# A two-layer graph convolution with a mixture of experts: linears of layer 0 packed tighter, and the last store of its rows split in three

## The edit

The linears of layer 0 are put into a group up to six at a time, where it was up to four, and after every second matmul of the group (the third, fifth, seventh, ...), where it was every third. What a group can take is still bounded by the tiles whose sums are complete: by the kernel's plan groups 30 to 36 take six each, group 37 two, groups 38 and 39 one each, and three linears stand after the last group. Layer 1 keeps three in a group and every third matmul. The last seven tiles of layer 0's result (42 to 48) are stored in three transfers, of four tiles, two tiles and one, each as soon as its tiles are ready; the counts that others wait for grow by two transfers.

```diff
+        LINEARS, LINEAR_STEP = (6, 3), (2, 3)
...
-                most = 1 if layer == 1 and n == 0 else 2 if k in ends else 4 - layer
+                most = 1 if layer == 1 and n == 0 else 2 if k in ends else LINEARS[layer]
...
+        LAST_STORES = ((0, 4), (4, 2), (6, 1))
+
+        def stored(n, layer):
+
+            more = len(LAST_STORES) - 1 if layer == 1 and n == (NCH - 1) % 2 else 0
+            return 16 * (SLOT_CH[n] * (layer + 1) + more)
...
                 for c in range(NCH):
-                    sp.wait_ge(y_ready, CH * (c + 1))
-                    sp.dma_start(rows_of(y_tab[1], c), tile3(X[:, c * CH * D:(c + 1) * CH * D])).then_inc(y_stored[c % 2], 16)
+                    for t, m in LAST_STORES if c == NCH - 1 else ((0, CH),):
+                        t += CH * c
+                        sp.wait_ge(y_ready, t + m)
+                        sp.dma_start(y_tab[1][t * P:(t + m) * P, :].rearrange("(t p) d -> p t d", p=P),
+                                     tile3(X[:, t * D:(t + m) * D], m)).then_inc(y_stored[c % 2], 16)
...
                 for layer in range(2):
                     for n in range(2):
-                        pool.wait_ge(y_stored[n], 16 * SLOT_CH[n] * (layer + 1))
+                        pool.wait_ge(y_stored[n], stored(n, layer))
...
-                                if j % 3 == 2 and j // 3 < len(FINISH[layer][1][k]):
-                                    i = FINISH[layer][1][k][j // 3]
+                                at, step = j - 2, LINEAR_STEP[layer]
+                                if at >= 0 and at % step == 0 and at // step < len(FINISH[layer][1][k]):
+                                    i = FINISH[layer][1][k][at // step]
```

More of the change, by code:

```diff
@@ L470, in _ @@
                 for n in range(2):
-                    sp.wait_ge(y_stored[n], 32 * SLOT_CH[n])
+                    sp.wait_ge(y_stored[n], stored(n, 1))
                 load_x()
```

## What the kernel has to compute

```python
def gcn_conv(x, src, dst, w, W, b, n):
    xw = x @ W
    deg = jax.ops.segment_sum(w, dst, num_segments=n)
    dinv = jnp.where(deg > 0, jax.lax.rsqrt(deg), 0.0)
    norm = dinv[src] * w * dinv[dst]
    out = jax.ops.segment_sum(xw[src] * norm[:, None], dst, num_segments=n)
    return out + b
# x: (6250, 256) float32, 100000 edges sorted by dst, self loops added
out = relu(gcn_conv(layernorm(x), src, dst, w, W1, b1, n))
out = gcn_conv(out, src, dst, w, W2, b2, n)
out = relu(batchnorm(out) * gamma + beta + layernorm(x))
x = x + out
x = x + experts(layernorm(x))      # 8 experts, the two best of each row
```

## Where the time went without the edit

| | |
|---|---|
| median of 3 runs | 2427.58 us (2427.42 to 2430.82) |
| the profiled execution | 2432.78 us, span 2431.0 us |
| TensorE busy | 1910.6 us, 79% of the span |
| GpSimd busy | 1699.6 us, 70% |
| VectorE busy | 898.5 us, 37% |
| ScalarE busy | 426.4 us, 18% |
| mean granted clock of TensorE | 0.874 |
| longest idle time of GpSimd between two gathers of layers 0 and 1 | 25.02 us, up to 1106.75 us |

### Its profile

The page is one execution under the profiler, slowest core; times in us unless marked ns, Lnnn a source line. Parts: engine busy times, 40 slices in busy tenths (PEclk is TensorE's granted clock), DMA queues, the critical chain, the costliest instruction groups (busy, mean ns, idle before and its releaser), DMA issues.

```text
span 2431.0 us, 29957 instructions
## 1 busy us (share of the span) xinstructions
PE 1910.6 (79%) x8514; PEld 1353.7 (56%) x8515; DVE 898.5 (37%) x2676; ACT 426.4 (18%) x1140; POOL 1699.6 (70%) x1679
## 2 busy tenths in 40 slices
PE   1184306899999997777999999999973737999998
PEld 0172204565555555554555656555543727999997
DVE  7993200222222224333223233333237773333332
ACT  0801000000000001110000000000004663444443
POOL 1887777777777777765777777777767444666675
PEclk6556757999999999898999999999985558999999
DMA  9997103656565654445555555656562145888885
GB/s 318 340 325 231 31 0 115 197 184 208 182 209 182 195 171 120 135 120 182 174 184 188 182 191 175 194 173 191 170 211 97 61 142 136 211 213 206 212 211 127
DMA packets 264105, 431.16 MB, mean 177 GB/s; under 512 B 39376, under 2 KB 147599, under 8 KB 263855
## 3 DMA queue, kind: packets, MB, share of 16 engines
q1 hardware_dynamic: 181167, 253.79, 31.3%
q0 software_dynamic: 81088, 173.80, 27.4%
q10 hardware_dynamic: 1728, 2.13, 0.3%
HBM read 339.36 MB, written 91.16 MB: 177 GB/s over the span
## 4 chain that ended last, share of the span: by engine, by line
POOL 55%; issue 18%; PE 16%; DVE 6%; DMA 3%; ACT 1%; SPq 0%; POOLq 0%; DVEq 0%; ACTq 0%
POOL arena L572 44%; POOL pair_weights L557 10%; PE psum L1680 7%; PE psum L1688 7%; DMA out_dram<-ACC 1%; PE psum L1671 1%; DVE edge_cols L1213 1%; DVE stats L1219 1%; DVE X L1216 1%; PE psum L1466 1%; DMA rows_for_experts<-ACC 1%; PE psum L1629 0%; DVE ACC L1322 0%; DVE ACC L1208 0%; DMA arena<-conv_rows,edge_cols 0%
## 5 line engine op out<-in xcount | busy, mean ns | idle before, releaser
L572 POOL DMA_INDIRECT arena<-conv_rows,edge_cols x1120 | 1066.9, 953 | 366.1 <-issue 366.1
L1507 PE MATMUL psum<-arena,X 128*128 128x512 f32 x1568 | 745.9, 600 | 46.8 <-DMA arena<-pair_weights 32.8
L1555 PE MATMUL psum<-arena 128*128 128x256 f32 x2240 | 599.1, 394 | 230.1 <-DMA arena<-conv_rows,edge_cols 220.1
L1555 PEld LDWEIGHTS psum<-arena 128*128 128x128 f32 x2240 | 423.5, 196 | 460.0 <-issue 363.8
L1507 PEld LDWEIGHTS psum<-arena,X 128*128 128x128 f32 x1568 | 299.7, 192 | 264.9 <-issue 212.3
L1143 DVE TENSOR_TENSOR ACC<-ACC,psum 128x256 f32 x80 | 33.7, 422 | 980.7 <-PE psum L1525 980.2
L557 POOL DMA_INDIRECT pair_weights<-scale_b,mean_b x224 | 252.2, 1126 | 117.1 <-issue 67.9
L1119 DVE TENSOR_SCALAR arena<-iota,edge_cols 128x128 f32<-128x128 f32 x1120 | 296.9, 362 | 6.1 <-issue 6.0
L647 POOL DMA_INDIRECT out_dram<-ACC x105 | 166.3, 1584 | 108.6 <-DMA out_dram<-ACC 77.3
L726 ACT ACTIVATE arena<-psum 128x256 f32<-128x256 f32 x80 | 30.7, 384 | 1045.2 <-PE psum L1555 1045.0
L1680 PE MATMUL psum<-ACC,arena 128*128 128x128 f32 x1680 | 207.9, 277 | 0.2 <-DVE ACC L1355 0.2
(11 more groups left out here) (287 smaller groups left out, 1432.2 us busy)
## 6 DMA issues: line engine op xcount, KB each, us to landing
arena<-pair_weights SPq DMA_DIRECT2D x371, 256.0 KB, 4.6
arena<-in_L_ffn_W_dram SPq DMA_DIRECT2D x113, 512.0 KB, 7.9
pair_weights<-zeros SPq DMA_DIRECT2D x4, 12544.0 KB, 65.1
arena<-conv_rows,edge_cols POOLq DMA_INDIRECT x1120, 2.8
conv_rows<-X SPq DMA_DIRECT2D x14, 896.0 KB, 5.8
X<-in_x_dram SPq DMA_DIRECT2D x12, 896.0 KB, 11.4
rows_for_experts<-ACC SPq DMA_DIRECT2D x7, 910.0 KB, 4.3
arena<-pair_weights SPq DMA_DIRECT2D x3, 1792.0 KB, 17.4
```

The lines of the kernel that those rows point to most:

```text
L572: pool.indirect_dma_start(G[:, n * D:(n + 1) * D], None, y_tab[layer], bass.IndirectOffsetOnAxis(srcT[:, t:t + 1], 0)).then_inc(gathered[n ...
L1507: ins = m.matmul(bank(6 + c, BW), X[:, t * D + c * P:t * D + (c + 1) * P], table, start=(t == 0), stop=(t == NT - 1))
L1555: ins = m.matmul(bank(2 * (k % 2), D), S[:, n * P:(n + 1) * P], G[:, n * D:(n + 1) * D], start=(j == 0), stop=(j == GT - 1))
```

## On the chip

The edit hardly moved the run time (-0.29%).

Over seven runs of each kernel the changed one took 2420.89 us (2419.21 to 2422.64) and the one before 2427.58 us (2427.01 to 2430.82). The ratio is 0.9971, with a 95% interval of 0.9959 to 0.9982: 6.7 us by the medians, 4.4 to 10.0 us by the interval. The forecast was 2418.8 us.

What follows compares the result with a forecast made beforehand. GpSimd was taken to set the pace at layer 0's end, with the stretch from its last gather to layer 1's first on the path. Linears 6.5 plus store 2.5 give 9 us, kept nearly whole: 2418.8 us, range 2414.5 to 2423.0.

Steps and rivals of the forecast that it cites:

- The six linears taken out of the stretch: After layer 0's last gather: three linears remain in place of nine, so the last tile is ready 6.5 us earlier.
- The last store: End of layer 0: storing one tile in place of seven takes an estimated 3 us against 5.49, giving 2.5 us.
- The dense groups fit: Groups 30 to 36: two more linears add 3 us, TensorE 16.4 of 17.5 us; GpSimd's gathers keep their spacing.
- The opposite case: Seven denser groups each 2 us over GpSimd's need: 14 us against 9 gained, about 2433 us; slower by over 0.2%: 0.03.
- The gain reaches the end: Layer 1, TensorE near always busy, starts earlier and keeps its length, so the 9 us reach the end nearly whole.

## Looking back

### Why the prediction was right, and where its terms were off

**The main cause.** The kernel became 6.7 us faster (2427.58 to 2420.89 us; 7.0 us when both were run again) because GpSimd starts the gathers of layer 1 sooner. The stretch from the start of the last gather of layer 0 to the start of the first of layer 1, in which the last linears, their relus and the last store have to end, took 25.97 us before and 16.93 and 18.23 us in two traces of the changed kernel. Each part gains when it is alone: with the split store alone the kernel took 0.9977 of the time before (5.6 us less, 3.4 to 7.8), with the tighter linears alone 0.9986 (3.4 us less, 1.2 to 5.6). What the tighter linears add on top of the split store is seen in the stretch, 20.70 us with the split store alone against 16.93 and 18.23; in the whole time it is 1.7 us by the medians (2422.79 to 2421.09 us), with intervals that overlap.

**The six linears taken out of the stretch.** The forecast gave 6.5 us to having three linears in place of nine after the last group. That is what they are worth with the clock at full speed on both sides: nine linears and their last relu were through 13.65 us after the last gather had landed (with the split store alone), three were through in 7.15 us (with the extra matmuls described below). The step that was mis-sized is that this 6.5 us would be had whole. From the trace of before (15.3 us) to the two of the changed kernel (10.2 and 11.3 us) it was 5.1 and 4.0 us. Packing the linears into the earlier groups leaves two linears in group 37 and one each in the last two groups, 38 and 39. TensorE has less to do there, and the granted clock stood at 0.50 to 0.56 between 1084 and 1092 us, so that four matmuls that had taken 1.12 us took 2.06, and the first linear's chain step took 2.08 us instead of 1.13. With extra matmuls put into those last three groups, which compute nothing that is used, the granted clock there was 1.00, the same four matmuls took 1.12 us, the stretch fell to 13.78 us and the kernel to 2417.07 us against 2429.09 us. So the low clock cost the changed kernel 3.0 and 4.1 us in its two traces (10.2 and 11.3 less 7.15). The load of the last groups is not all that decides: the kernel before, with four linears in each group, lost 1.6 us to the low clock in its own trace, and with the same groups and the split store the clock was 1.00 there. What makes two executions of the same groups differ stays open. The Trainium skill, Advanced Engine Details and Errata, section Clock Domains, says that the array's clock is gated to 1.2 GHz when idle; the trace agrees in direction, and shows the granted clock at 0.50 also from 1063 to 1071 us, where TensorE was busy for 6.58 of 8 us.

**The last store.** The forecast was 3 us for a last store of one tile in place of seven, 2.5 us saved. It took 1.84, 1.71, 1.78, 1.81 and 1.71 us in five traces, beside 5.49 and 5.42 us for seven tiles, so 3.6 to 3.8 us were saved. The forecast took its size from the gathers, 2.8 us for as many rows, and allowed for the loads of pair weights right behind; a plain store of one tile landed sooner than a gather here, also with those loads behind it. The Trainium skill, DMA: Bandwidth & Descriptors, section Anatomy of one DMA, gives about 2.0 us fixed plus bytes over 436 GB/s for a transfer on the GpSimd path. These stores are issued by SyncE. As an estimate from that page one tile of 131 KB would take 2.3 us and seven 4.1 us; the measurements decide, and they are below that for one tile and above it for seven.

**The two errors against each other.** Linears 4.0 to 5.1 us and store 3.7 us make 7.7 to 8.8 us, and the stretch shrank by 7.7 and 9.0 us in the traces. The forecast of 8.8 us less came from 6.5 + 2.5 less a little: the linears were put 1.4 to 2.5 us too high and the store 1.2 us too low, and that the sum came out close is in part luck. The traces also flatter the gain, since the kernel before was traced in an execution 5.2 us above its median, 1.6 us of it from the low clock in this stretch. With that taken off, the stretch before would be 24.3 us and the shrinking 6.1 to 7.4 us, an estimate, near what the medians show (6.7 and 7.0 us); whether most executions of the kernel before are spared that 1.6 us is not shown. The interval of the measurement (4.4 to 10.0 us) holds 8.8 us, so the 2 us between forecast and median are not shown to be a real shortfall.

**The dense groups fit.** The forecast put TensorE at 16.4 us of work in a group of 17.5 us with six linears, 3 us more than with four, and expected GpSimd to keep its spacing. It did: from group 30 to the last gather of layer 0 (905.5 to 1080.0 us) no idle time of GpSimd between two gathers was over 0.31 us. But the 3 us were too many. TensorE was busy for 14.15 us in the window from 975 to 993 us, and for 12.73 us in the same window with four linears in a group and the same granted clock of 1.00, so two linears more were 1.4 us. The forecast had 1.5 us for each; in the stretch after the last gather one follows the other every 1.08 us at the full clock (0.86 and 0.22 us). The opposite case, groups that each take 2 us more than GpSimd needs, did not happen.

**The gain reaches the end.** The forecast had layer 1 start earlier and keep its length. This held: 10.2 us between the two profiled spans, 9.0 of them from the stretch. The reason given, a layer 1 in which TensorE is nearly always busy, is not what set the length. The 560 gathers of layer 1 took 702.9 us, one every 1.257 us, and those of layer 0 one every 1.255 us; no idle time of GpSimd between two gathers of layer 1 was over 0.31 us, so it never waited for TensorE, which was busy for 646 of 700 us. What follows the last gather took 618.0 to 621.4 us in seven traces, with no order by the edits; so the whole time of one execution moves by some 3 us there alone.

### What to carry to other kernels

Work between the last item of a stage and the first of the next is on the path, and the transfer at the very end should be a small piece: one tile in place of seven saved 3.7 us for two more issues. When work is moved forward out of the tail behind a stage, look at what TensorE has left to do just before that tail. Here the tail then ran in large part at 1.2 GHz, which cost 3.0 and 4.1 us of the 6.5 us that the moved linears are worth at the full clock. Check the granted clock of the tail in windows of a few us, and consider spreading the moved work so that the last groups keep some; real linears left in the last group were not tried together with few after it.

### What the runs showed of the hardware

- Idle places in a group can cost time later. Thirty-three useless matmuls in the last three groups shortened the stretch after them by 3.2 and 4.5 us against the two traces of the changed kernel, with the granted clock at 1.00 in place of 0.50 to 0.56.
- Filling the groups ahead of the last one was not enough: with five linears in group 38 and one in group 39, the last, the clock was 1.00 from 1063 to 1071 us and 0.50 from 1079 to 1088 us, and the last four matmuls took 2.06 us as in the changed kernel. Whether filling the last group alone would do was not tried.
- The last four matmuls of layer 0's groups took 2.06 us in the four traces with one linear in the last group, and 1.11 to 1.12 us in the three with four linears or extra matmuls there.
- The same kernel had 16.93 and 18.23 us for the stretch in two executions, by whether the third linear ran at the low clock (0.88 or 1.62 us for its step).
- A store of 131 KB from SBUF to HBM landed in 1.71 to 1.84 us, an indirect gather of as many bytes in a median of 2.8 us.
